# Edge counts by halves of the destinations, accumulated in PSUM

## The edit

The edges are sorted by source tile and, within a tile, by half of the destinations ("side", 1600 nodes each): 50 buckets for 25. The rank comparison carries a weight of 1 or 512 (`PACK`) so that one scan ranks both sides; bucket offsets are added by 100 bf16 products on PE (`add_offsets`), and `join_sides` picks the side's rank and offset. The load of the last rows of x waits for `blank`. `span_sides` gives begin and length of every bucket.

In the loop a group belongs to one side, so it has four banks of 400 columns. There are seven groups an iteration (`TURN`), 182 in all. The counts go on accumulating in PSUM over all groups of all iterations, and a side's snapshot is the running count. ScalarE copies each bank into the snapshot, seven of which rotate; the addition `step` is gone. SP writes 400 KB a group. The order is woven by column: one weighted sum, then one or two count steps. One-hots are made three groups ahead (`LEAD`), four sums rotate (`SUMS`), gathers are released by four columns (`QUARTER`), and the weighted one-hots that GpSimd made are made by VectorE (`weigh`).

In the dense stages tile 0 is a difference too, against `base`, the last snapshot of the other side (or zero), which SP loads a pass ahead, at tile 10. SP's loop over the five passes is written out. The third pass (1280 to 1919) straddles the sides: each tile takes two transfers, each five tiles two register reads. GpSimd gathers four boundary snapshots for two (`ends`), and the steps behind the loop make five products and reductions for three.

```diff
+        def sides():
+            c(v.tensor_scalar(late[:, :], keys[1][:, :], float(Tally.SIDE), None, ALU.is_ge))
+            c(v.tensor_scalar(weight[:, :], late[:, :], float(PACK - 1), 1.0, ALU.mult, ALU.add))
         def rank_step(q, j):
-            if j < NT:
+            if j < NT and q == 0:
+                v.scalar_tensor_tensor(oh[:, j, :], hi[:, 0, :], k.iota[0:EP, j:j + 1], weight[:, :], ALU.is_equal, ALU.mult).then_inc(hot[0], 1)
+            elif j < NT:
                 v.tensor_scalar(oh[:, j, :], hi[:, q, :], k.iota[0:EP, j:j + 1], None, ALU.is_equal).then_inc(hot[q], 1)
             if j:
                 v.wait_ge(hot[q], j)
                 v.tensor_tensor_scan(rank(j - 1), k.onerow[0:EP, 0:EC], oh[:, j - 1, :], 0.0, ALU.mult, ALU.add).then_inc(ranked[q], 1)
...
+        def offset_sides():
+            v.wait_ge(offsets[0], 1)
...
+            c(v.tensor_copy(sides_i[:, :, :].rearrange("p r t -> p (r t)"), fronts[:, :]))
+            c(v.tensor_scalar(piece_i[:, :, :], sides_i[:, :, :], 255, None, ALU.bitwise_and))
+            c(v.tensor_copy(pieces[:, :, :, 0], piece_i[:, :, :]))
+            c(v.tensor_tensor(pieces[:, :, :, 1], fronts[:, :].rearrange("p (r t) -> p r t", r=2), pieces[:, :, :, 0], ALU.subtract))
+        def spread_offsets(r, n):
+            s = slice(n * G, n * G + G)
+            v.tensor_tensor(spread_off[:, r, s, :, :].rearrange("p t a m -> p (t a) m"), k.ident[0:EP, 0:EP].unsqueeze(1).broadcast_to([EP, 2 * G, EP]),
+                            spread(pieces[0:EP, r, s, :].rearrange("p t a -> p (t a)"), EP), ALU.mult).then_inc(away_from, 1)
+        def weigh_sides(j):
+            v.scalar_tensor_tensor(rank(j), oh[:, j, :], 0.0, rank(j), ALU.is_gt, ALU.mult).then_inc(weighed[0], 1)
...
+        def join_sides():
+            v.wait_ge(summed[0], 1)
+            c(v.tensor_copy(pos_i[:, :], ppos[0:EP, 0:EC]))
+            c(v.tensor_scalar(hi_i[:, :], pos_i[:, :], PACK - 1, None, ALU.bitwise_and))
+            c(v.tensor_scalar(pos_i[:, :], pos_i[:, :], PACK.bit_length() - 1, None, ALU.arith_shift_right))
+            c(v.tensor_tensor(lane[:, :], hi_i[:, :], poff[0][0:EP, 0:EC], ALU.add))
+            c(v.scalar_tensor_tensor(tile[:, :], poff[1][0:EP, 0:EC], 1.0 / PACK, pos_i[:, :], ALU.mult, ALU.add))
+            c(v.scalar_tensor_tensor(lane[:, :], late[:, :], 0.0, lane[:, :], ALU.is_equal, ALU.mult))
+            c(v.tensor_tensor(tile[:, :], tile[:, :], late[:, :], ALU.mult))
+            c(v.scalar_tensor_tensor(slot[:, :], lane[:, :], -1.0, tile[:, :], ALU.add, ALU.add))
...
         split(0)
+        sides()
         for j in range(NT + 1):
             rank_step(0, j)
-        count(0)
-        offset(0)
+        count_sides()
+        offset_sides()
+        for n in range(NG):
+            spread_offsets(0, n)
         for j in range(NT):
-            weigh(0, j)
+            weigh_sides(j)
+        for n in range(NG):
+            spread_offsets(1, n)
         mark(0)
         high_hots(0)
         high_hots(1)
-        place(0, lane[:, :], tile[:, :])
+        join_sides()
+        v.memset(k.x[:, NT - 1, :], 0.0).then_inc(blank, 1)
+        place(0, lane[:, :], tile[:, :], slot[:, :])
...
+        def add_offsets(r, n):
+            pe.wait_ge(away_from, r * NG + n + 1)
+            for j in range(n * G, n * G + G):
+                for a in range(2):
+                    mm = pe.matmul(poff[r][0:EP, 0:EC], spread_off[:, r, j, a, :], oh[:, j, :], start=j == 0 and a == 0, stop=j == NT - 1 and a == 1)
+            return mm
...
         offset(0)
+        for n in range(NG):
+            add_offsets(0, n)
         for j in range(NT):
             add_rank(0, j)
+        for n in range(NG):
+            mm = add_offsets(1, n)
+        mm.then_inc(summed[0], 1)
...
 ROWS = 3
-GROUPS = 2 * (ST // RING) * ROWS
-WIDE = 4 * P
-BANKS = (NP + WIDE - 1) // WIDE
+TURN = 7
+GROUPS = ST // RING * TURN
+SIDES = 2
+SIDE = NP // SIDES
+BUCKETS = SIDES * NT
+WIDE = 400
+BANKS = SIDE // WIDE
 BLANK = ST
-RING = 3
+RING = TURN
+LEAD = 3
...
+STEPS = tuple(range(TURN * BANKS * c // RING, TURN * BANKS * (c + 1) // RING) for c in range(RING))
+HOTS = tuple(range(TURN * ROWS * c // RING, TURN * ROWS * (c + 1) // RING) for c in range(RING))
+QUARTER, SUMS, SHARE = 4, 4, HALF // 2
...
                 g.indirect_dma_start(rows[:, j, :], None, table,
                                      bass.IndirectOffsetOnAxis(ap=ix[:, j:j + 1], axis=0)).then_inc(landed[j].sem, 16)
-                if j % HALF == HALF - 1:
-                    for m in range(j + 1 - HALF, j + 1 - HALF + SHARE):
-                        g.tensor_scalar(oh[:, m, :], k.iota[:, 0:P], near_by[:, 0, m:m + 1], near_by[:, 1, m:m + 1],
-                                        ALU.is_equal, ALU.mult).then_inc(oh_ready, 1)
...
+        with sp.Fori(0, iters) as i:
+            for u in range(TURN):
+                n = i * TURN + u
+                sp.wait_ge(taken, BANKS * n + 2 * BANKS)
                 sp.sem_inc(passed, 1)
                 sp.dma_start(counts[ds(n * P, P), :], snap[:, u, :]).then_inc(stored[u], 16)
         for u in range(R):
-            sp.wait_ge(stored[u], 16 * (GROUPS // R))
+            sp.wait_ge(stored[u], 16 * iters)
...
+            ahead, j = m // ROWS + LEAD, m % ROWS
+            n, u = i * TURN + ahead, ahead % TURN
             v.wait_ge(counted, BANKS * n + BANKS)
...
+            v.tensor_scalar(ohr[:, u, j, :], near[:, 0:WIDE], in_order[:, 0, ds(n * ROWS + j, 1)], None, ALU.is_equal).then_inc(hot, 1)
+            v.tensor_scalar(ohl[:, u, j, :], near[:, :], in_order[:, 1, ds(n * ROWS + j, 1)], None, ALU.is_equal).then_inc(hot, 1)
+        def add(i, j, tile):
+            v.wait_ge(summed, i * RING + j + 1 + RING)
+            v.wait_ge(added, i * RING + j + SUMS)
+            v.tensor_tensor(acc[:, :, ts(tile, P)], acc[:, :, ts(tile, P)],
+                            sums[j % SUMS].rearrange("p (k n) -> p k n", k=KD), ALU.add).then_inc(added, 1)
+        def weigh(i, h, m):
+            col = i * RING + h * HALF + m
+            v.tensor_scalar(oh[:, h * HALF + m, :], k.iota[:, 0:P], kl[:, ds(col, 1)], wl[:, ds(col, 1)], ALU.is_equal, ALU.mult).then_inc(oh_ready, 1)
+        def turn(i, end=False):
+            for j in range(RING):
+                h, at = divmod(j, HALF)
+                for m in HOTS[j]:
+                    if not (end and m // ROWS + LEAD >= TURN):
+                        hots(i, m)
+                if at == 0:
+                    tiles = load_tiles(v, tile_numbers, own, i * RING + h * HALF)
+                add(i, j, tiles[at])
+                if not end:
+                    if at >= SHARE:
+                        weigh(i + 1, h, at - SHARE)
+                    if j % QUARTER == QUARTER - 1:
+                        now = slice(j + 1 - QUARTER, j + 1)
+                        v.tensor_copy(ix[:, now], gi[:, ds(i * RING + RING + now.start, QUARTER)]).then_inc(staged, 1)
+        for m in range(LEAD * ROWS):
+            hots(0, m - LEAD * ROWS)
+        for h in range(2):
+            for m in range(SHARE):
+                weigh(0, h, m)
+        with v.Fori(0, iters - 1) as i:
+            turn(i)
+        turn(iters - 1, end=True)
...
+        def take(i, s):
+            u, q = divmod(s, BANKS)
+            n = i * TURN + u
+            if q == 0:
+                a.wait_ge(stored[u], 16 * i)
+                a.sem_inc(passed, 1)
+            a.wait_ge(counted, BANKS * n + TURN * BANKS + q + 1)
+            a.copy(snap[:, u, q * WIDE:(q + 1) * WIDE], pc[:, q, 0:WIDE]).then_inc(taken, 1)
+        for n in range(2 * len(ACTED) + 1):
+            one_hot(0, 0, n)
+        middle = TURN * BANKS // 2
         with a.Fori(0, iters) as i:
...
+            for s in range(TURN * BANKS):
+                take(i, s)
+                if s < middle:
+                    one_hot(i, 1, s)
+                else:
+                    one_hot(i + 1, 0, s - middle)
...
+        pe.wait_ge(emptied, 1)
+        nothing = snap[:, R - 1, :].bitcast(BF16)
+        for q in range(BANKS):
+            pe.matmul(pc[:, q, 0:WIDE], nothing[:, 0:P], nothing[:, 0:WIDE], start=True, stop=False, skip_group_check=True)
+        def count(i, u, q):
+            n = i * TURN + u
             pe.wait_ge(taken, BANKS * n + q + 1)
             for j in range(ROWS):
                 if q == 0:
                     pe.wait_ge(hot, (n * ROWS + j) * 2 + 2)
-                mm = pe.matmul(pc[:, q, 0:w], ohl[:, u, j, ts(q, P)], ohr[:, u, j, 0:w], start=j == 0, stop=j == ROWS - 1)
+                mm = pe.matmul(pc[:, q, 0:WIDE], ohl[:, u, j, ts(q, P)], ohr[:, u, j, :], start=False, stop=False, skip_group_check=True)
             mm.then_inc(counted, 1)
...
+        def add_up(i, j):
+            h, at = divmod(j, HALF)
+            pe.wait_ge(added, i * RING + j + 1)
+            landed[j].wait(pe, 16 * i + 16)
+            if at in ACTED:
```

(63 more changed lines are left out.)

331 lines of the change are left out of this document (154 added, 177 removed).

## What the kernel has to compute

```python
# layer 0: weighted sum over the edges
msgs = edge_val[:, None] * h[edge_col]
out = jax.ops.segment_sum(msgs, edge_row, num_segments=N_NODES)
# layers 1 (three times) and 2 (once): unweighted graph convolution with self-loops
deg = jax.ops.segment_sum(jnp.ones(dst.shape, jnp.float32), dst, num_segments=N)
norm = (dinv[src] * dinv[dst])[:, None]
agg = jax.ops.segment_sum(t[src] * norm, dst, num_segments=N)
```

## The kernel as it stood

| | us |
|---|---|
| three runs | 5770.41 to 5772.94, median 5772.87 |
| profiled execution, own time | 5823.76 |
| its span | 5821.9 |
| sorting | 9 to 471 |
| preparation of the counts | 471 to 507 |
| counting loop, 26 iterations | 507 to 1436 |
| behind the loop | 1436 to 1445 |
| `a2`, three layers | 1838 to 2322 |
| `a4`, one layer | 3186 to 3357 |

### Its profile

How to read it: one execution, slowest core, us unless ns; L and a number is a source line. 1 busy time by engine, 2 the same in 40 slices (tenths; PEclk the granted TensorE clock), 3 DMA queues, 4 the chain that set the end, 5 groups by cost and what they waited for, 6 DMA issues and landing times. The chain is left out here.

```text
span 5821.9 us, 88382 instructions
## 1 busy us (share of the span) xinstructions
PE 4466.4 (77%) x21839; PEld 3247.4 (56%) x21840; DVE 3374.8 (58%) x6977; ACT 2383.6 (41%) x6299; POOL 2645.2 (45%) x2222
## 2 busy tenths in 40 slices
PE   5955999998794999799993957647566666474887
PEld 3533555555684999677883935523244444342587
DVE  9845888887555887510004752234699999736011
ACT  6974777776221000212321022214466566422343
POOL 4876888886123677362221604333354544110021
PEclk9987999999797999899996978857577777786998
DMA  1113555555554445205664405642254444401056
GB/s 34 13 14 102 196 193 196 201 200 180 171 190 120 133 129 159 59 2 178 197 193 148 129 28 158 185 148 76 56 140 133 135 134 133 131 25 32 0 177 192
DMA packets 452014, 730.69 MB, mean 126 GB/s; under 512 B 86818, under 2 KB 347244, under 8 KB 451340
## 3 DMA queue, kind: packets, MB, share of 16 engines
q1 hardware_dynamic: 355420, 539.85, 29.3%
q0 software_dynamic: 84048, 176.55, 11.4%
q10 hardware_dynamic: 12384, 12.32, 0.7%
HBM read 512.78 MB, written 215.01 MB: 125 GB/s over the span
## 5 line engine op out<-in xcount | busy, mean ns | idle before, releaser
L2719 POOL DMA_INDIRECT mx_at_rows<-heads,mx_at_ix x416 | 492.4, 1184 | 638.0 <-PE mx_at_pa L2765 521.6
L1271 PE MATMUL a_pa<-a_diff,a_high 128*128 128x320 f32 (+1 forms) x2000 | 608.8, 319 | 168.3 <-DVE a_low L1179 162.2
L1004 PE MATMUL at_pc<-at_ohr,at_ohl 128*128 128x512 bf16 (+1 forms) x3276 | 696.8, 357 | 36.6 <-DVE at_ohl L859 20.3
L1836 POOL DMA_INDIRECT e_xb<-table,source x188 | 181.6, 966 | 1152.4 <-issue 828.8
L781 POOL DMA_INDIRECT at_rows<-table,at_ix x416 | 582.3, 1400 | 155.2 <-issue 121.0
L1814 DVE TENSOR_TENSOR e_ys<-e_py,e_bl 128x256 f32<-128x256 f32 x188 | 79.9, 425 | 982.8 <-PE e_py L1763 654.0
L966 ACT CAST y_sb<-at_pc 128x512 uint16<-128x512 f32 (+1 forms) x1092 | 515.8, 566 | 276.3 <-PE at_pc L1004 203.2
L221 POOL DMA_INDIRECT rec_dst<-edge_rec,edge_to x400 | 562.5, 1406 | 130.0 <-issue 119.3
L1793 ACT ACTIVATE e_h<-e_phid,e_b 128x256 f32<-128x256 f32 (+1 forms) x760 | 332.6, 438 | 695.4 <-PE e_phid L1751 637.2
L1272 PE MATMUL a_pa<-a_diff,a_low 128*128 128x320 f32 (+1 forms) x2000 | 591.8, 310 | 0.0
L1751 PE MATMUL e_phid<-e_xt,e_w 128*128 128x256 f32 (+1 forms) x2800 | 524.7, 345 | 3.4 <-ACT e_xt L1781 3.1
(11 more groups left out here) (650 smaller groups left out, 8265.2 us busy)
## 6 DMA issues: line engine op xcount, KB each, us to landing
counts<-at_snap SPq DMA_DIRECT2D x157, 800.0 KB
a_cu<-counts SPq DMA_DIRECT2D x500, 160.0 KB
mx_work<-bc SPq DMA_DIRECT2D x160, 320.0 KB
e_w<-in_L_ffn_W SPq DMA_DIRECT2D x33, 1024.0 KB
e_wl<-in_L_ffn_W SPq DMA_DIRECT2D x32, 1024.0 KB
e_wl<-in_L_ffn_Wd SPq DMA_DIRECT2D x32, 1024.0 KB
e_w<-in_L_ffn_w SPq DMA_DIRECT2D x16, 1024.0 KB
e_wl<-in_L_ffn_w SPq DMA_DIRECT2D x16, 1024.0 KB
```

What stands on the lines that cost most here:

```text
L1004: mm = pe.matmul(pc[:, q, 0:w], ohl[:, u, j, ts(q, P)], ohr[:, u, j, 0:w], start=j == 0, stop=j == ROWS - 1)
L1271: pe.matmul(pa[:, q, 0:H], high[rows, s, ts(q // 2, P)], moving, start=s == 0, stop=False)
L2719: g.indirect_dma_start(self.rows[:, h * STEP + j, :], None, self.table, bass.IndirectOffsetOnAxis(ap=self.ix[:, h, j:j + 1], axis=0)).then ...
```

## Forecast, written ahead of the run

The prediction took VectorE and PE to be both full in the counting loop; loop -286, sorting +32, preparation +5, behind the loop +4, dense stages +58 gave -187, scaled to -186: 5587 us, range 5505 to 5680.

## Timing with the edit

The kernel now needs 4.9% less time.

The changed kernel takes 5487.39 us (median of 4 runs, 5487.06 to 5493.43), the kernel before 5771.64 (4 runs): ratio 0.9506, 95% interval 0.9495 to 0.9518, 284 us less. I had forecast 5587 with a range of 5505 to 5680: right in sign, 100 us short in size, and outside the range.

What follows compares the result with a forecast made beforehand.

Steps and rivals of the forecast that it cites:

- The loop: Counting loop: PE 23.8 and VectorE 24.3 us give 24.5 us an iteration, a gain of 286 us (207 to 337).
- two register fetches 4.3, unchanged: Counting loop, VectorE: fetching tile numbers twice an iteration still costs 4.3 us, as in the kernel before.
- What bounds the kernel before: Old counting loop: VectorE (33.7) and PE (35.4 of 35.7 us an iteration) both full, so relieving one wins little.
- The gathers: GpSimd in the counting loop: 16 gathers an iteration at 1.02 us plus 0.30 between them, 21.1 us.
- rival B: Counting loop: gathers stay near 1.42 us and set the pace, 27.5 us an iteration, 5665 us in all; chance 0.17.
- C: Counting loop: gathers stand still during VectorE's one-hot operations, 33.5 us an iteration, 5820 us in all; chance 0.06.
- D: Counting loop doesn't shrink because PE and ScalarE alternate on the four running counts, 5700 us and more; chance 0.05.
- Sorting: Sorting the edges, ahead of the loop: added work costs 32 us (24 to 43).
- the preparation: Preparation ahead of the loop: about ten more VectorE operations, +5 us; first-iteration one-hots, +6.5 us.
- Behind the loop: Steps after the counting loop: two more product and reduction pairs and some copies, +4 us.
- The dense stages: Dense stages: SP's doubled transfers and reads in the third pass and double base loads in the second, +58 us.
- Rival A: Dense stages: the doubled transfers stay hidden behind the rings, so 5529 us in all; chance 0.14.

Runs made afterwards that it cites:

- a_two_of_three: Changed kernel with the second of every three count products left out (output wrong): 5456.65 us, 20.3 us an iteration.
- a_one_transfer: Changed kernel with one transfer and one register read in the third dense pass, second side left out (output wrong): 5469.35 us.
- b_fetch_behind: Kernel before with the register fetch of tile numbers moved behind the first three compare pairs of a half: 5795.75 us, 35.9 us an iteration.
- b_light_behind: Kernel before with three of four GpSimd one-hots left out and the register fetch behind the first three compare pairs (output wrong): 5698.09 us.
- b_no_addition: Kernel before with VectorE's snapshot addition cut from 3200 to 64 counts (output wrong): 5677.80 us, 31.5 us an iteration.
- a_fetch_first: Changed kernel with the register fetch put back to the head of each half, ahead of the compares: 5491.43 us, 21.3 us an iteration.

## Looking back

### Why the prediction was wrong, point by point

- **The loop, 24.5 us an iteration for 21.3: the step that failed.** It was the larger of PE's 23.8 and VectorE's 24.3, and both were too large. PE: the terms 0.227 a product and 1.11 for a pair of columns were durations of groups, which end with a tail that the next group covers. By the starts of the same rows the pair takes 953.73 - 952.79 = 0.94; with 0.168 a product, as measured after, PE comes to 84 x 0.168 + 8 x 0.94 = 21.6, and with the 0.45 a column of the new rows to 21.3. That PE alone sets the new pace is what `a_two_of_three` showed. For VectorE I had used starts, and said why. The Trainium skill (TensorE: Matmul & The Clock Gate, "Step-by-step: what each phase is for") says that the gap between back-to-back products is their columns and not the drain besides; 400 columns at 2.4 GHz are 0.167 us, and the trace agrees with 0.168.
- VectorE: "two register fetches 4.3, unchanged" was the other half of the error. Of VectorE's idle time after, 11.6 us in 26 iterations wait for nothing that the profile shows, 0.4 an iteration; 38.8 us more are waits for PE, and the earlier trace rows had 110.7 in all. No idle time stands at the branch either (0.8 forecast), and each addition takes 0.07 less (starts 0.33 apart, not 0.40). VectorE's need is 19.4, not 24.3.
- **What bounds the kernel before** was wrong too, though the sum didn't use it: "VectorE and PE are both full" should have been VectorE (34.6) and GpSimd (all of the 35.0). The row for it was there: 566 us of gathers and 150 of idle time that is all issue or index copies, with the one-hots 768 of 929 busy.
- **The gathers** fell to 0.96, below the 1.02 forecast, and rival B (27.5 us an iteration) and C (33.5) needed them slow: both are out. D is out, since PE has no pause.
- **Sorting** (+31.2 for +32), the preparation (+9.7 for +11.5): right, by the terms given (the largest, the offset products, 16.8 for 19). The first scatter comes at 104.93, forecast 107. Behind the loop -2.3 for +4: the two snapshot additions that ended the old loop, of 1.73 us each, weren't counted as gone.
- **The dense stages**: the mechanism was right, SP's second transfers and reads set the third pass; the size was 33 us of third passes for 48, since SP's own work per tile is 0.67 us (starts in `a_one_transfer`) and not the 0.77 that I took, and 1 in the second passes for 10. Another 11 us that I hadn't priced lie in the other passes of `a2`, most in the first and fifth of its first two layers (34.4 to 37.7 and 33.7 to 36.2 in layer 2). `a_one_transfer` has most of them too, so the second transfer isn't their cause; it stays open. Rival A (all hidden) is out, although its 5529 is the nearest number. Behind `a2`, 8 us came back: in the kernel before GpSimd's last scatters end 4.4 us behind PE's last product (2339.47) and hold up the next stage; after, they end at 2048.2 and PE at 2058.97. PE's pause behind `a2` is 11.79 us before and 4.98 after, and 11.78 again in `a_one_transfer`, where PE ends first as before.

```profile
2342.71 1.19 POOL L221 DMA_INDIRECT rec_dst<-edge_rec,edge_to  x1 [0.30 <-issue]
```

```profile
2046.64 1.55 POOL L221 DMA_INDIRECT rec_dst<-edge_rec,edge_to  x1 [0.30 <-issue]
```

- **The range** (5505 to 5680) had its lower end from 22.5 us an iteration and half of rival A. The 22.5 comes out of none of its terms: additions at 0.36 leave VectorE at 23.7, and PE at the bare column rate, with the fp32 products still at 1.11 a pair, needs 22.9. With the tails still in it, it was no bound for the 21.3 that came.

### What to carry to other kernels

Count an engine's need in a pipelined loop from start to start, for every engine and also for GpSimd, whose idle time between descriptors is part of its need; a duration of a group is an upper bound. Where two engines stand within 1 or 2% of each other, taking work from one of them alone shows little, and an instruction that also slows a neighbour is worth more than its own time. A queue that only issues (SP here) can become the bound where its work per tile doubles: count its instructions like those of any engine.

### What the runs showed of the hardware that I had not expected

The register fetch of eight numbers takes 0.59 us at least, and the Trainium skill (DMA: Bandwidth & Descriptors, "Latency and other measured facts") gives about 0.6 as its floor, which the trace bears out. But it took 1.66 us in the old loop. In the traces its length goes with the time since the last snapshot write was issued: with writes of 800 KB it takes mostly 1.4 to 2.0 us when it starts 0.7 to 1.1 us after one, 1.3 to 1.7 at 1.6 to 2.0 (`b_fetch_behind`; 0.9 at 2.0 in `b_light_behind`), and mostly 0.6 to 0.76 at 2.3 to 3.0 (`b_no_addition`); with writes of 400 KB 0.9 to 1.3 at 0.6 us, and mostly 0.6 at 0.3 or beyond 1.9. That the write is the cause was not tried by itself.

Gathers hold up compares, though compares hardly lengthen gathers (0.96 us on the mean). In the loop of the kernel after:

```profile
802.23 0.95 POOL L873 DMA_INDIRECT at_rows<-table,at_ix  x1 [0.30 <-issue]
802.77 0.49 DVE L952 TENSOR_SCALAR y_sb<-at_near,at_in_order 128x400 bf16<-128x400 f16 x1
803.18 0.33 DVE L953 TENSOR_SCALAR at_ohl<-at_near,at_in_order 128x512 bf16<-128x512 f16 x1
```

The first compare begins 0.54 us into a gather, and the next starts only when the gather ends (802.23 + 0.95 = 803.18), 0.41 us later where 0.23 is usual. In 570 to 1100 us, 188 of the 217 compares that start 0.5 us or more into a gather and would end before it are held up, most of them to its end; in `a_fetch_first` 269 of 271. It costs VectorE 1.2 us an iteration in the kernel after, an estimate from the starts, and is part of its 19.4. The cause was not tried.
